# Value rows stored without their ones, and the order of the opening jobs of an attention kernel

### What is the reference?

```python
h = take(W, x, axis=0)                                    # 2 x 1024 x 256
qkv = layernorm(h) @ Wqkv_w.T + Wqkv_b
q, k, v = heads of qkv                                    # 16 heads of 16
mask = triu(full((S, S), -10000.0), 1)
context = attention(q, k, v, mask)                        # softmax(q k' / 4 + mask) v
for _ in range(2):
    context = attention(context, k, v, mask)
h = h + context @ out_w.T + out_b
mid = einsum('amh,ehn->aemn', layernorm(h), w1)           # 8 experts
h = h + einsum('aemn,enh->amh', mid, w2)
```

### What does the change do?

Values go to DRAM without ones: the staging tile and the DRAM tensor have half the size, and the four stores of a block of 512 rows become one. A load brings the rows into a new tile `vin`, with a semaphore of its own, and GpSimd copies them for each step into `vst`, which is filled with ones once at the start. The value jobs of a block come directly after its query and key jobs, ahead of the next turns. The first stack's queries and keys are loaded as soon as the parts of the first sequence have landed, ahead of the values. The expert parts are no longer one a job: none in the first jobs, 10 by the eighteenth, 18 in the last fourteen, and the row scores begin two jobs earlier. VectorE, TensorE and ScalarE wait for biases and weights where these are first used, the value and output weights come over another queue, and the residual buffer `rs` has two slots in place of three. The places are shown in the order of the file.

```diff
 
 MUL_LEAD = 5
-NAT_FROM, NAT_PER = 24, 3
-
-
-def front_mul(k):
+HOLD, EARLY_JOBS, EARLY_PARTS = 4, 18, 10
+NAT_FROM, NAT_PER = 22, 3
+
+
+def parts_by(p):
+
+    if p < EARLY_JOBS:
+        return max(0, p + 1 - HOLD) * EARLY_PARTS // (EARLY_JOBS - HOLD)
+    late = 4 * (NEXP - 1) - EARLY_PARTS
+    return EARLY_PARTS + (p + 1 - EARLY_JOBS) * late // (32 - EARLY_JOBS)
+
+
+def front_muls(k):
 
     p = k - MUL_LEAD
-    return divmod(4 + p, 4) if 0 <= p < 4 * (NEXP - 1) else None
-
-
-def front_turn(k):
-
-    p = k - MUL_LEAD
-    return (2 + p // 4, p % 4) if 0 <= p < 4 * (NEXP - 2) else None
+    return [divmod(4 + x, 4) for x in range(parts_by(p - 1), parts_by(p))] if p >= 0 else []
+
+
+def front_turns(k):
+
+    first = [(1, part) for part in range(4) if k - MUL_LEAD == 2 + part // 2]
+    return first + [(e + 1, part) for e, part in front_muls(k) if e + 1 < NEXP]
 
 
...
 PIECES_Q = (0, 1, 2, 0, 1, 0)
 PIECES_K = (0, 0, 0, 1, 1, 2)
-LOADS = len(PIECES_Q) + len(PIECES_K) + 1
+LOADS = len(PIECES_Q) + len(PIECES_K)
 CWRITES = 8
 QWRITES = 4
...
         rstd = sb("rstd", [P, NT], F32)
         hn = sb("hn", [P, 4, D], F32)
-        vt = sb("vt", [P, 4, GROUPS, HG, 2, HD], F32)
+        vt = sb("vt", [P, 2, GROUPS, 4, GW], F32)
+        vin = sb("vin", [P, 3, TB, GW], F32)
         w12 = sb("w12", [P, 2, D], F32)
         work = sb("work", [P, 12288], F32)
...
         for n in range(4):
             jobs += [("qk", m, n) for m in range(4)]
+            jobs += [("v", 2 * n, n), ("v", 2 * n + 1, n)]
             if n < 3:
                 jobs += [("turn", 2 * n + 2, 0), ("turn", 2 * n + 3, 0)]
-            jobs += [("v", 2 * n, 0), ("v", 2 * n + 1, 0)]
         RING = 2
         W_BANK = (PV_BANK, 2)
...
                     sp.dma_start(wn[g * GW:(g + 1) * GW, m, :],
                                  wqkv[row:row + GW, :].rearrange("(h d) c -> d h c", h=HG)).then_inc(in_w, 16)
-            sp.dma_start(wn[:, 4:6, :], wqkv[2 * D:3 * D, :].rearrange("(m p) c -> p m c", p=P)).then_inc(in_w, 16)
-            sp.dma_start(own[:], out_w.rearrange("(m p) c -> p m c", p=P)).then_inc(in_w, 16)
             sp.dma_start(bias_v[:], bqkv[2 * D:3 * D].partition_broadcast(P)).then_inc(in_b, 16)
             sp.dma_start(bias_o[:], out_b.partition_broadcast(P)).then_inc(in_b, 16)
...
                         sp.dma_start(dst.rearrange("a r t -> r a t"),
                                      parts[x_n % 4][g * GW:(g + 1) * GW]).then_inc(part_out[x_n % 4], 16)
-                for k in range(4 * n, 4 * n + 4):
-
-                    sp.wait_ge(job_dve, k // 2 + 1)
-                    dst = v_d[GROUPS * b:GROUPS * (b + 1), :, k % TB, :].rearrange("g s f -> s g f")
-                    sp.dma_start(dst, vt[:, k % 4].rearrange("p g h o d -> p g (h o d)")).then_inc(vt_out[k % 4], 16)
+            def values_out(n):
+                b, half = n // 2, n % 2
+                sp.wait_ge(job_dve, 2 * n + 2)
+                at = GROUPS * b
+                dst = v_d[at:at + GROUPS, :, 4 * half:4 * half + 4, :].rearrange("g s j f -> s g (j f)")
+                sp.dma_start(dst, vt[:, n % 2].rearrange("p g j f -> p g (j f)")).then_inc(vt_out[n % 2], 16)
 
             def parts_landed(b):
                 for r in range(4):
                     sp.wait_ge(part_out[r], 16 * 4 * (b + 1))
-                    sp.wait_ge(vt_out[r], 16 * 2 * (b + 1))
+
+            def values_landed(b):
+                for r in range(2):
+                    sp.wait_ge(vt_out[r], 16 * (b + 1))
 
             def load(s):
...
                     sp.dma_start(qst[rows, s.u, :].rearrange("p (T c) -> p T c", T=2), q_d[at, pq].rearrange("T (d h) t -> d T (h t)", h=HG)).then_inc(stack_in[s.u], 16)
                     sp.dma_start(kst[rows, s.u, :], k_d[at, pk].rearrange("(d h) t -> d (h t)", h=HG)).then_inc(stack_in[s.u], 16)
-                sp.dma_start(vst[:, s.u].rearrange("p j h d -> p (j h d)"),
-                             v_d[at].rearrange("s j f -> s (j f)")).then_inc(stack_in[s.u], 16)
+            def load_values(s):
+
+                at = s.n % BG
+                if s.n > 2:
+                    sp.wait_ge(v_set, s.n - 2)
+                sp.dma_start(vin[:, s.u].rearrange("p j f -> p (j f)"),
+                             v_d[at].rearrange("s j f -> s (j f)")).then_inc(v_in[s.u], 16)
 
             def max_to_stack(s, T):
...
                 sp.sem_inc(scratch[u], WBASE)
             parts_out(0)
+            values_out(0)
             parts_out(1)
             parts_landed(0)
             load(Step(0, 0))
+            values_out(1)
             parts_out(2)
             load(Step(0, 1))
+            values_landed(0)
+            load_values(Step(0, 0))
+            load_values(Step(0, 1))
+            values_out(2)
             parts_out(3)
+            values_out(3)
             parts_landed(1)
+            values_landed(1)
             max_to_stack(Step(0, 0), 0)
             for n in range(STEPS):
...
                 pool.tensor_tensor(msp[:, T, 2, :], mrest[:, T], msp[:, T, 1, :], ALU.subtract).then_inc(max_split, 1)
 
+            def spread_values(s):
+
+                pool.wait_ge(v_in[s.u], 16 * (s.n // 3 + 1))
+                if s.n > 2:
+                    pool.wait_ge(prob_used, NQ * (s.n - 2))
+                pool.tensor_copy(vst[:, s.u, :, :, 0:HD], vin[:, s.u].rearrange("p j (h d) -> p j h d", d=HD)).then_inc(v_set, 1)
+
             def step(s, has_ctx, has_split, has_next):
                 c = s.add(-1)
                 for what, *at in PLAN:
+                    if what == "copy" and at[0] == 0 and has_next:
+                        spread_values(s.add(1))
                     if what == "parts" and has_next:
                         split_max(s.add(1), at[0])
...
 
 
+            act.dma_start(wn[:, 4:6, :], wqkv[2 * D:3 * D, :].rearrange("(m p) c -> p m c", p=P)).then_inc(in_v, 16)
+            act.dma_start(own[:], out_w.rearrange("(m p) c -> p m c", p=P)).then_inc(in_v, 16)
             load_first(act, 0, w_first[0])
-            act.wait_ge(in_w, 16 * 10)
             load_second(act, 0, w_second[0])
+            act.wait_ge(in_w, 16 * 8)
             load_first(act, 1, w_first[1])
             load_second(act, 1, w_second[1])
...
             def make_mid(x_n):
                 act.wait_ge(x_rest, x_n + 1)
-                act.copy(parts[x_n % 4][:, 1, :], rs[:, x_n % 3, :]).then_inc(x_mid, 1)
+                act.copy(parts[x_n % 4][:, 1, :], rs[:, x_n % 2, :]).then_inc(x_mid, 1)
 
             act.wait_ge(bias_ready, 1)
...
             dve.tensor_scalar(bias_qk[:, 2:4], misc[:, NT + 2:NT + 4], KEY_SCALE, None, ALU.mult).then_inc(bias_ready, 1)
             link(dve.memset(mx[:], ROW_LOW))
-            dve.wait_ge(in_w, 16 * 10)
-            dve.wait_ge(in_b, 16 * 2)
-
             def make_rest(x_n):
                 dve.wait_ge(x_hi, x_n + 1)
-                if x_n >= 3:
-                    dve.wait_ge(x_lo, x_n - 2)
-                dve.tensor_tensor(rs[:, x_n % 3, :], xs[:, x_n % 3, :], parts[x_n % 4][:, 0, :],
+                if x_n >= 2:
+                    dve.wait_ge(x_lo, x_n - 1)
+                dve.tensor_tensor(rs[:, x_n % 2, :], xs[:, x_n % 3, :], parts[x_n % 4][:, 0, :],
                                   ALU.subtract).then_inc(x_rest, 1)
 
             def make_low(x_n):
                 dve.wait_ge(x_mid, x_n + 1)
-                dve.tensor_tensor(parts[x_n % 4][:, 2, :], rs[:, x_n % 3, :], parts[x_n % 4][:, 1, :],
+                dve.tensor_tensor(parts[x_n % 4][:, 2, :], rs[:, x_n % 2, :], parts[x_n % 4][:, 1, :],
                                   ALU.subtract).then_inc(x_lo, 1)
 
...
                         dve.wait_ge(job_done, jobs.index(("turn", 2 * n - 1, 0)) + 1)
                     normalise(n, std_ready, hn).then_inc(hn_ready, 1)
-                if kind == "turn" and a == 0:
-                    for part in range(4):
-                        turn_w(1, part)
                 if kind == "qk":
                     make_rest(x_n)
...
                     for r in range(2):
                         blk = 2 * a + r
-                        if blk < 4:
-                            dve.wait_ge(consts, 5)
-                        else:
-                            dve.wait_ge(vt_out[blk % 4], 16 * (blk // 4))
+                        if blk == 0:
+                            dve.wait_ge(in_b, 16 * 2)
+                        if blk % 4 == 0 and c >= 2:
+                            dve.wait_ge(vt_out[c % 2], 16 * (c // 2))
                         last = dve.tensor_tensor(
-                            vt[:, blk % 4, :, :, 0, :],
-                            ps[:, k % RING, 256 * r:256 * r + 256].rearrange("p (g h d) -> p g h d", g=GROUPS, h=HG),
-                            bias_v[:].rearrange("p (g h d) -> p g h d", g=GROUPS, h=HG), ALU.add)
+                            vt[:, c % 2, :, blk % 4, :],
```

(36 more changed lines are left out.)

### What does the profiler show before the change?

One profiled execution on the slowest core, in us unless ns is written; L12 is line 12 of the kernel. 1 busy time (PEld: TensorE's weight loads), 2 busy tenths in 40 slices (PEclk: granted clock), 3 DMA queues, 4 the chain that ended last, 5 costly groups with the idle time before them and its releaser, 6 DMA issues.

```text
span 854.8 us, 17005 instructions
## 1 busy us (share of the span) xinstructions
PE 812.3 (95%) x6018; PEld 415.7 (49%) x6018; DVE 731.6 (86%) x1393; ACT 552.0 (65%) x1122; POOL 257.6 (30%) x485
## 2 busy tenths in 40 slices
PE   2979968999999999999999999999999999999997
PEld 2767755344444444444444444444444444444456
DVE  3557737989999999999999999999999999899645
ACT  1224303577877787777867787777777777677661
POOL 7721000323334333433333333333232212312210
PEclk9989989899999999999999999999999999999999
DMA  9986989446754676447844666457744775450103
GB/s 240 264 252 203 259 193 189 78 61 101 119 78 83 98 101 96 83 80 100 120 74 82 95 107 94 80 85 100 103 82 72 99 110 72 80 84 6 26 8 104
DMA packets 53691, 93.21 MB, mean 109 GB/s; under 512 B 13652, under 2 KB 39528, under 8 KB 50280
## 3 DMA queue, kind: packets, MB, share of 16 engines
q1 hardware_dynamic: 47592, 73.26, 51.6%
q0 software_dynamic: 3552, 14.68, 6.1%
q10 hardware_dynamic: 2464, 4.19, 1.9%
HBM read 70.53 MB, written 18.87 MB: 105 GB/s over the span
## 4 chain that ended last, share of the span: by engine, by line
PE 81%; DMA 7%; DVE 5%; POOL 3%; ACT 2%; issue 2%; SPq 1%; POOLq 0%; DVEq 0%; ACTq 0%
PE ps L1039 24%; PE ps L1024 23%; PE ps L1008 22%; PE ps L1011 5%; DMA work<-in_L_ffn_w 3%; PE ps L1077 3%; POOL h L540 2%; DVE mx L811 2%; PE ps L996 2%; DMA vst<-v_ones 2%; PE ps L1125 1%; DMA v_ones<-vt 1%; PE ps L1048 1%; PE ps L1131 1%; DMA qst<-mrow 1%
## 5 line engine op out<-in xcount | busy, mean ns | idle before, releaser
L696 ACT ACTIVATE work<-ps 128x512 f32<-128x512 f32 (+1 forms) x960 | 478.2, 555 | 149.7 <-PE ps L1024 132.3
L811 DVE TENSOR_REDUCE mx<-ps 128x1 f32<-128x512 f32 (+3 forms) x912 | 535.5, 650 | 28.1 <-PE ps L1011 18.8
L1008 PE MATMUL ps<-kst,qst 96*128 96x512 bf16 (+3 forms) x1152 | 323.2, 330 | 10.3 <-DMA vst<-v_ones 6.6
L1024 PE MATMUL ps<-qst,kst 99*128 99x512 bf16 (+3 forms) x1152 | 306.4, 328 | 5.7 <-ACT work L696 3.1
L1039 PE MATMUL ps<-work,vst 128*32 128x512 f32 (+3 forms) x2304 | 221.3, 494 | 0.7 <-POOL work L597 0.7
L597 POOL TENSOR_SCALAR_AFFINE_SELECT work<-work 128x512 f32<-128x512 f32 x192 | 125.0, 651 | 240.1 <-ACT work L696 238.2
L1008 PEld LDWEIGHTS ps<-kst,qst 96*128 96x128 bf16 x1152 | 112.9, 98 | 107.1 <-DVE mx L811 49.2
L1024 PEld LDWEIGHTS ps<-qst,kst 99*128 99x128 bf16 x1152 | 100.5, 98 | 127.8 <-ACT work L696 52.1
L1011 PE MATMUL ps<-mask_r,mask_l 128*128 128x128 bf16 x768 | 148.3, 221 | 0.0
L1039 PEld LDWEIGHTS ps<-work,vst 128*32 128x32 f32 x2304 | 57.6, 109 | 104.1 <-ACT work L696 49.2
L1011 PEld LDWEIGHTS ps<-mask_r,mask_l 128*128 128x128 bf16 x768 | 75.9, 99 | 30.9 <-issue 0.5
(11 more groups left out here) (87 smaller groups left out, 424.6 us busy)
## 6 DMA issues: line engine op xcount, KB each, us to landing
qst<-q_parts SPq DMA_DIRECT2D x144, 128.0 KB, 6.4
kst<-k_parts SPq DMA_DIRECT2D x144, 128.0 KB, 7.1
vst<-v_ones SPq DMA_DIRECT2D x24, 512.0 KB, 10.6
work<-in_L_ffn_w POOLq DMA_DIRECT2D x24, 256.0 KB, 6.9
work<-in_L_ffn_w POOLq DMA_DIRECT2D x6, 1024.0 KB, 10.2
q_parts<-qT SPq DMA_DIRECT2D x64, 96.0 KB, 2.0
v_ones<-vt SPq DMA_DIRECT2D x16, 256.0 KB, 5.8
q_parts<-qst SPq DMA_DIRECT2D x16, 192.0 KB, 8.2
```

What stands on the lines that cost most here:

```text
L696: act.activation(dst, src, ACT.Exp).then_inc(key_used, 1)
L811: dve.tensor_reduce(mx[:, heads[0]:heads[-1] + 1, i, half], src, AX.X, ALU.max).then_inc(nat_used, 1)
L1008: last = pe.matmul(o, qst[0:KS, s.u, q0:q0 + P], kst[0:KS, s.u, S * a + k0:S * a + k0 + w], start=True, stop=not diag)
L1024: last = pe.matmul(ps[:, ST_BANK + unit % ST_RING, x_h * w:(x_h + 1) * w], kst[0:KM, s.u, S * a + P * j:S * a + P * (j + 1)], qst[0:KM, s. ...
```

### What were the times without the change?

| what | before |
|---|---|
| median of 3 runs | 857.02 us (855.29 to 857.2) |
| the profiled execution, its own time | 856.81 us |
| its span in the trace | 854.8 us |
| TensorE (PE) busy | 812.3 us, 95% of the span |
| VectorE (DVE) busy | 731.6 us, 86% |
| ScalarE (ACT) busy | 552.0 us, 65% |
| GpSimd (POOL) busy | 257.6 us, 30% |
| loads of values into the stack | 24, 512 KB each, median 10.6 us from issue to landing |
| stores of values | 16, 256 KB each, median 5.8 us |
| chain that ended last | PE 81%, DMA 7%, DVE 5%, POOL 3% |

### Faster or slower?

Run time went up by 0.92%.

The changed kernel takes 864.76 us (median of 4 runs, 861.86 to 865.44) against 857.11 us before (855.29 to 857.68, 4 runs). The ratio is 1.0092 with a 95% interval of 1.0078 to 1.0107: it is slower by 0.9%.

A forecast was written before the change was run, and what follows sets the result against it. It took TensorE's program order in the opening as the bound: 4.40, 6.56 and 1.43 us, together 12.4 us, less 3 us for late parts left about 9 us, hence 848 us, 8 times in 10 between 842 and 854 us.

The forecast's parts named there:

- the 4.40 us of waiting for weights: TensorE's idling for expert weights in the opening; with few expert parts early, it should mostly go.
- 3 us would cover what the late parts cost: Opening: TensorE waiting more often for ScalarE to empty two job banks, less slack for loads; 3 us, an estimate.
- Its strongest way to the other side: Weights for 18 late parts come too slowly; opening ends some 3 us later, near 860 us; slower by over 0.3%: 0.08.
- The wait for the first stack: Opening: TensorE's 6.56 us until the first stack's value load lands, plus 1.43 us slower value job behind, both go.
- The end of the opening: Bounded by VectorE, mostly row maxima; six more units move into the jobs, handing over of maxima stays; nothing counted.
- The steps: TensorE busy 70.00 of 70 us, so halving value loads gives nothing; GpSimd's new copy falls where idle, costs nothing.

### Why was the prediction wrong?

**The main cause.** The change sends the second stack's loads out 25 us earlier (101.67 us, it was 126.67), ahead of the values they used to stand behind, and asks for the seventh expert's second matrix 18 us later (104.75 us, it was 86.48). So they meet: that matrix takes 19.5 us to land, and TensorE waits 7.78 us for it. With the second stack's loads, and the value transfers that stand behind them in SyncE's queue, held back until that matrix is there, it lands in 8.7 us, the wait is gone, and the kernel takes 854.51 us in place of 864.76: 0.9976 of the kernel before in place of 1.0092. More than the whole loss hangs on that meeting; how much of it is the stack's and how much the values' was not tried apart.

**Why 7.78 us of waiting cost about 10 us.** TensorE's granted clock was 0.74 from 120 to 140 us, its lower level (1.2 of 2.4 GHz) for part of that time, after it had sat idle. The part, three scores and a projection behind the wait took 7.20 us; with the second stack's loads held back, at a granted clock of 1.00, the same pieces take 1.73 + 0.65 + 1.72 = 4.10 us. The stop thus costs 7.78 + 3.10 = 10.9 us, and the medians differ by 10.3 us. That the two are so close is in part luck: the first wait was 2 us longer in the held kernel, and the two profiled executions differ by 6.3 us only, as that of the changed kernel was its fastest.

**The step that failed: that the 4.40 us of waiting for weights would mostly go, and that 3 us would cover what the late parts cost.** Waits for weights did not go, they grew from 4.57 to 15.34 us. The prediction looked at the stops one by one, and took each off the sum as if the loads behind it came no later for that. The DMA engines, 0.97 and 1.01 busy from 80 to 120 us before, had nothing to spare there: in these runs loads that went earlier took their time from others. What the 3 us were first put down to, ScalarE emptying the job banks, did not grow (0.82 us of waiting, it was 0.81). Its strongest way to the other side, late weights and 860 us, was what happened, at more than twice the price (7.65 us over before, not 3), and for another reason than the count of parts: with the new spacing alone, in the kernel before, the kernel took 855.51 us, though one wait for weights of 14.0 us is there too.

**The wait for the first stack.** It was right that the values would leave this way: 6.56 us became nothing. But this gain was not kept. With the parts evenly spaced and the start put back, so that the values' changes and the early stacks are what is left, the kernel took 856.71 us, 0.9998 of before. Waits of 7.60 us for weights and 3.06 us for ScalarE to empty a job's bank, 10.66 us together, stood in place of the 11.9 us of long and short stops before (4.57 for weights, 6.56 for the stack, 0.81 for ScalarE). More was lost at the end of the opening: TensorE transposed the maxima 3.7 us earlier (148.72 us, it was 152.42), but only 1.8 us of that were left at the first product with values, with a new wait of 1.76 us for the maxima and a granted clock of 0.69 from 140 to 160 us, which was 0.83 before.

**The start.** The prediction left it out. The first weight transposes began at 16.96 us in place of 12.33, the first expert's products 3.66 us later, with the first expert's second matrix and the value and output weights now loading beside the query and key weights; which of these weighs most was not tried. Put back alone the order of the first loads gave 2.2 us by the medians (862.53 us, with ranges that overlap); most of the earlier start was waited away at the next weights. Put back with the parts evenly spaced it gave 3.6 us (856.71 us against 860.29), nearly all of it.

**The sum in the traces.** The first expert's products begin 3.7 us later. From there to the first product with values, TensorE's waits add up to 19.4 us, where they were 15.8: those for weights and stack rose by 15.34 - 11.13 = 4.2 us, those for VectorE's row maxima fell from 3.5 to 0.9 us, and the new one for the maxima from DRAM is 1.6 us. The work between the waits took 2.7 us less; the stretches right behind the stops cost about 4.8 us more than at full clock in both kernels, so that the difference lies elsewhere, and it was not taken apart. 3.7 + 3.6 - 2.7 = 4.6 us, which is the delay of the first product with values, and with 0.7 us of the steps and the tail the spans differ by 5.3 us.

**The end of the opening.** The prediction counted nothing for it, as the handing over of the maxima stays. Two things changed there. With six more score units among the jobs, the waits for VectorE's maxima shrank by 2.6 us. But three units in place of nine are then left to do while the maxima go through DRAM, and TensorE waits 1.6 to 1.9 us for them in all six kernels with the earlier scores, and not at all in the kernel before nor in the one with the new spacing alone.

**The steps.** It was right that they would not change: from the first product with values to the end 691.3 us before, 692.1 us after, with 8.4 MB less to move and GpSimd's copy of 0.61 us for each step.

### What carries over to other kernels?

Where the DMA engines are full, a stop that ends with a transfer cannot simply be taken off the sum; look at what else is under way while the load waited for is on its way, and at when each of the loads is needed. A load that nobody needs for a long time (here 60 us) belongs behind one that is needed soon (here in 12 us): one wait ahead of it was worth 10 us. Asking for weights later left the time as it was (ratio 0.9981), and so did the earlier stacks with evenly spaced parts and the old start (0.9998); both together, with the old start, took 1.0066 of before. So two such moves have to be placed on one time line before they are priced.

### What did the runs show of the hardware?

Second matrices of 1 MB from GpSimd's queue landed in 5.2 to 12.0 us in the eight traces while no stack load was under way, and in 9.8 to 20.5 us while stack loads of 128 KB from SyncE's queue were; being on another queue did not shield them. The Trainium skill says in "DMA: Bandwidth & Descriptors", section "Issuing engines are not separate DMA queues", that transfers started by the sync, scalar or GpSimd engine run on the same 16 DMA engines and interleave. This trace agrees: the same load takes 19.5 us with the other queue's loads around it and 8.7 us without. The meeting alone does not set the time: with the second stack held, the last second matrix went out amid that stack's loads, at 118.06 us, and landed in 9.8 us. And one that went out 10 us behind the last load of the first stack in the changed kernel, at 85.09 us, took 15.1 us, though TensorE did not have to wait for it; stack loads and a store of values were still under way.

One stop of TensorE cost 1.4 times its own length: behind 7.78 us of idling, work of 4.10 us took 7.20 us.
